# First attention: causal mask by a GpSimd selection behind the exponential, three weight buffers, value products one step later

### Which function is being tuned?

```python
qkv = jnp.einsum('bsd,ed->bse', x, w_qkv) + b_qkv        # 16 heads of 16
...
scores = jnp.einsum('bhqd,bhkd->bhqk', q, k) / math.sqrt(Hd)
causal = jnp.triu(jnp.full((S, S), -jnp.inf, dtype=scores.dtype), k=1)
scores = scores + causal[None, None]
attn = jax.nn.softmax(scores, axis=-1)
out = jnp.einsum('bhqk,bhkd->bhqd', attn, v)
out = jnp.transpose(out, (0, 2, 1, 3)).reshape(B, S, D)
return jnp.einsum('bsd,ed->bse', out, w_out) + b_out
```

### What does the change do?

The key-major mask product (L438) goes; the row-major one (L408) stays. Behind each exponential on the diagonal GpSimd sets the weights of masked pairs to zero in place, and the value products wait for that. The weights get three buffers in place of two, and value products run two steps behind the scores in place of one. The products that read the denominators (`sums`) are each split in two of 64 output partitions. The row that says when a group of queries has ended follows the new lag.

```diff
@@ -137,6 +137,7 @@
 GROUPS = HEADS // QUAD
 VROW = HD + 1
 PARTS = 3
+PROBS = 3
 TERMS = [(i, j) for i in range(PARTS) for j in range(PARTS - i)]
 SROWS = len(TERMS) * HD
 MROWS = slice(SROWS, SROWS + PARTS)
@@ -178,7 +179,7 @@
         negmax = sb("a0_negmax", [P, 2, QUAD * B * HALF, HALF, TPC])
         m_rest = sb("a0_m_rest", [P, 2, QUAD * B * HALF, TPC])
         m_part = sb("a0_m_part", [P, 2, QUAD * B * HALF, TPC, PARTS], BF16)
-        prob = sb("a0_prob", [P, 2, QUAD, CH])
+        prob = sb("a0_prob", [P, PROBS, QUAD, CH])
         o = sb("a0_o", [P, 2, CH])
         rden = sb("a0_rden", [P, 2, TPC, QUAD])
         xn_wide = xn[:, :, :].rearrange("p t d -> p (t d)").rearrange("p (c k) -> p c k", c=DC)
@@ -190,6 +191,7 @@
         bias_ready = core.sem("a0_bias_ready")
         ones_ready = core.sem("a0_ones_ready")
         o_zero = core.sem("a0_o_zero")
+        masked = core.sem("a0_masked")
         v_done = core.sem("a0_v_done")
         v_ready = core.sem("a0_v_ready")
         proj_done = core.sem("a0_proj_done")
@@ -229,6 +231,7 @@
         NS, NP, NR, NW, BEATS = len(steps), len(pieces), len(rounds), len(wides), 2 * len(steps)
         ALL_BEATS, ALL_PIECES, ALL_ROUNDS = GROUPS * BEATS, GROUPS * NP, GROUPS * NR
         LAG = 3
+        BEHIND = PROBS - 1
         FIRST = 2 * QUAD
 
         def from_query(h, kb):
@@ -256,9 +259,19 @@
 
         def ended_at(i):
 
-            if i % 2 == 0 or i < 2 or (i // 2 - 1) % NS not in last_step:
+            s = i // 2 - BEHIND
+            if i % 2 == 0 or s < 0 or s % NS not in last_step:
                 return None
-            return (i // 2 - 1) // NS * NW + last_step[(i // 2 - 1) % NS]
+            return s // NS * NW + last_step[s % NS]
+
+        def diagonal(s):
+
+            _, h, kb = steps[s % NS]
+            return kb >= h * TPC
+
+        def masks_to(s):
+
+            return 2 * len([k for k in range(s + 1) if diagonal(k)])
 
         def wides_done(r):
 
@@ -359,8 +372,24 @@
                     pool.wait_ge(m_step, at + 3)
                     pool.tensor_tensor(out[:, :, 2], left, out[:, :, 1], ALU.subtract).then_inc(m_ready, 1)
 
-                for r in range(ALL_ROUNDS):
+                def mask(i):
+
+                    s = i // 2
+                    _, h, kb = steps[s % NS]
+                    q0 = from_query(h, kb)
+                    at = prob[:, s % PROBS, i % 2 * 2:i % 2 * 2 + 2, q0:q0 + P]
+                    pool.wait_ge(exp_ready, i + 1)
+                    pool.affine_select(out=at, in_=at, compare_op=ALU.is_ge, fill=0.0, base=0, pattern=[[0, 2], [1, P]],
+                                       channel_multiplier=-1).then_inc(masked, 1)
+
+                cut = [r for r in range(ALL_ROUNDS) if r < FIRST - 1 or turn_beat[r] < LAG]
+                for r in cut:
                     split(r // NR, r % NR)
+                for i in range(ALL_BEATS):
+                    for r in turn_at(i + LAG):
+                        split(r // NR, r % NR)
+                    if diagonal(i // 2):
+                        mask(i)
 
             @block.tensor
             def _(pe):
@@ -430,12 +459,9 @@
                         pe.wait_ge(exp_ready, every - 1)
                     for e in range(2):
                         j, bank = i % 2 * 2 + e, ST_BANK + every % 2 * 2 + e
-                        diagonal = kb >= h * TPC
                         mm = pe.matmul(ps[:, bank, q0:CH], k_stack[0:MROWS.stop, g % 2, j, b * S + kb * P:b * S + (kb + 1) * P],
                                        q_stack[0:MROWS.stop, g % 2, j, b * S + h * CH + q0:b * S + (h + 1) * CH],
-                                       start=True, stop=not diagonal)
-                        if diagonal:
-                            mm = pe.matmul(ps[:, bank, q0:q0 + P], cmask[:, :], identb[:, :], start=False, stop=True)
+                                       start=True, stop=True)
                     mm.then_inc(st_done, 1)
 
                 def weigh(every, e):
@@ -444,12 +470,15 @@
                     b, h, kb = steps[s]
                     half = (CH - from_query(h, kb)) // 2
                     at = slice(CH - (2 - e) * half, CH - (1 - e) * half)
-                    pe.wait_ge(exp_ready, 2 * every + 2)
+                    if e == 0:
+                        pe.wait_ge(exp_ready, 2 * every + 2)
+                        if diagonal(every):
+                            pe.wait_ge(masked, masks_to(every))
                     if kb + e == 0 and g * NW + wides.index((b, h)) >= 1:
                         pe.wait_ge(o_ready, g * NW + wides.index((b, h)))
                     for j in range(QUAD):
                         mm = pe.matmul(ps[32 * j:32 * j + VROW, O_BANK, at], v[:, b * TPB + kb, g * QUAD + j, :],
-                                       prob[:, every % 2, j, at], start=kb + e == 0,
+                                       prob[:, every % PROBS, j, at], start=kb + e == 0,
                                        stop=kb == (h + 1) * TPC - 1, skip_group_check=True)
                     if e == 1:
                         mm.then_inc(pv_done, 1)
@@ -459,8 +488,10 @@
                     pe.wait_ge(o_ready, w + 1)
                     pe.wait_ge(side_read, side_of["sums", w])
                     for i in range(TPC):
-                        mm = pe.matmul(ps[:, SIDE_BANK, i * QUAD:(i + 1) * QUAD], o[:, w % 2, i * P:(i + 1) * P], den_of[:, :],
-                                       start=True, stop=True)
+                        for k in range(2):
+                            at = i * P + k * (P // 2)
+                            mm = pe.matmul(ps[k * (P // 2):(k + 1) * (P // 2), SIDE_BANK, i * QUAD:(i + 1) * QUAD],
+                                           o[:, w % 2, at:at + P // 2], den_of[:, :], start=True, stop=True)
                     mm.then_inc(side_done, 1)
 
                 def shares(w):
@@ -481,8 +512,8 @@
                     turned_scores(i)
                     for k in pieces_at(i)[:1]:
                         piece(k)
-                    if i >= 2:
-                        weigh(i // 2 - 1, i % 2)
+                    if i >= 2 * BEHIND:
+                        weigh(i // 2 - BEHIND, i % 2)
                     for k in pieces_at(i)[1:]:
                         piece(k)
                     for r in turn_at(i):
@@ -491,8 +522,9 @@
                         sums(ended_at(i - 2))
                     if ended_at(i - 4) is not None:
                         shares(ended_at(i - 4))
-                for e in range(2):
-                    weigh(GROUPS * NS - 1, e)
+                for k in range(BEHIND, 0, -1):
+                    for e in range(2):
+                        weigh(GROUPS * NS - k, e)
                 sums(GROUPS * NW - 1)
                 shares(GROUPS * NW - 1)
 
@@ -538,9 +570,9 @@
                     q0 = from_query(h, kb)
                     bank = ST_BANK + i % 2 * 2
                     act.wait_ge(st_done, i + 1)
-                    if s >= 2:
-                        act.wait_ge(pv_done, s - 1)
-                    act.activation(prob[:, s % 2, i % 2 * 2:i % 2 * 2 + 2, q0:CH], ps[:, bank:bank + 2, q0:CH],
+                    if s >= PROBS:
+                        act.wait_ge(pv_done, s - PROBS + 1)
+                    act.activation(prob[:, s % PROBS, i % 2 * 2:i % 2 * 2 + 2, q0:CH], ps[:, bank:bank + 2, q0:CH],
                                    ACT.Exp).then_inc(exp_ready, 1)
                     for r in turn_at(i):
                         maxima_in(r)
```

### What did one profiled run look like?

The page is one execution under the profiler, slowest core; times in us unless marked ns, Lnnn a source line. Parts: engine busy times, 40 slices in busy tenths (PEclk is TensorE's granted clock), DMA queues, the critical chain, the costliest instruction groups (busy, mean ns, idle before and its releaser), DMA issues. The chain is left out here.

```text
span 2374.4 us, 40450 instructions
## 1 busy us (share of the span) xinstructions
PE 1753.4 (74%) x14921; PEld 1226.5 (52%) x14921; DVE 1451.3 (61%) x3650; ACT 883.0 (37%) x1998; POOL 688.8 (29%) x801
## 2 busy tenths in 40 slices
PE   4599999987998336664397878888875497856662
PEld 2344444565776125654165657777764264535442
DVE  4476677341223569999786268888887864462222
ACT  2145655421222143333442145555541471442220
POOL 4211111014002426664631012222210401036884
PEclk9789999978999669998698865555556797867997
DMA  3611020072422112221001710000000100066856
GB/s 104 153 15 35 22 55 2 1 244 93 134 63 70 43 47 77 75 71 54 0 2 31 132 20 2 2 2 2 2 2 0 38 1 25 8 198 156 179 95 157
DMA packets 113247, 143.10 MB, mean 60 GB/s; under 512 B 36663, under 2 KB 93532, under 8 KB 112924
## 3 DMA queue, kind: packets, MB, share of 16 engines
q1 hardware_dynamic: 95516, 111.13, 16.8%
q0 software_dynamic: 15360, 27.28, 5.7%
q10 hardware_dynamic: 2176, 2.10, 0.3%
HBM read 97.42 MB, written 43.02 MB: 59 GB/s over the span
## 5 line engine op out<-in xcount | busy, mean ns | idle before, releaser
L577 DVE TENSOR_REDUCE a_negmax<-ps 128x1 f32<-128x512 f32 (+3 forms) x384 | 207.5, 556 | 82.7 <-PE ps L408 37.7
L543 ACT ACTIVATE a_prob<-ps 128x1024 f32<-128x1024 f32 (+1 forms) x192 | 155.4, 811 | 109.5 <-PE ps L438 71.2
L1228 POOL TENSOR_TENSOR s_drive<-s_size,s_b_wide 128x1024 f32<-128x1024 f32 x64 | 150.7, 2356 | 138.2 <-DVE s_h L1383 70.8
L1985 POOL TENSOR_TENSOR t_k_tok<-t_packed,t_head_w 128x256 f32<-128x256 f32 x128 | 77.4, 626 | 385.2 <-PE ps L2071 339.5
L1283 PE MATMUL ps<-ident,s_part 128*128 128x128 f32 x1024 | 130.3, 281 | 64.8 <-DVE s_part L1391 64.8
L1283 PEld LDWEIGHTS ps<-ident,s_part 128*128 128x128 f32 x1024 | 124.3, 195 | 75.4 <-DVE s_part L1391 70.7
L1383 DVE TENSOR_TENSOR_SCAN s_h<-ps,s_drive 128x1024 f32<-128x1024 f32 x64 | 146.6, 2290 | 2.6 <-POOL s_drive L1228 2.6
L2187 ACT ACTIVATE t_k_wide<-t_kT,t_row_head 128x64 f32<-128x64 f32 x512 | 127.9, 331 | 28.7 <-DVE t_qT L2303 28.7
L97 PE MATMUL ps<-ident,xn 128*128 128x128 f32 x224 | 45.6, 368 | 120.5 <-DVE xn L84 118.8
L405 PE MATMUL ps<-a_k_stack,a_q_stack 96*128 96x512 bf16 (+3 forms) x384 | 131.1, 345 | 4.6 <-DVE a_negmax L577 2.8
L1332 ACT ACTIVATE ps<-s_dt,s_a_neg 128x1024 f32<-128x1024 f32 x64 | 71.6, 1118 | 165.8 <-DVE s_h L1383 156.8
(11 more groups left out here) (471 smaller groups left out, 4357.7 us busy)
## 6 DMA issues: line engine op xcount, KB each, us to landing
s_b_wide<-s_b_rows SPq DMA_DIRECT2D x32, 512.0 KB, 3.7
m_w_gu<-L_ffn_gate_up SPq DMA_DIRECT2D x64, 192.0 KB, 3.5
a_parts<-a_part SPq DMA_DIRECT2D x48, 128.0 KB, 2.0
a_q_stack<-a_parts SPq DMA_DIRECT2D x96, 64.0 KB, 2.8
a_k_stack<-a_parts SPq DMA_DIRECT2D x96, 64.0 KB, 2.9
m_w_d<-L_ffn_down SPq DMA_DIRECT2D x64, 96.0 KB, 3.8
m_w<-L_ffn_w13T SPq DMA_DIRECT2D x2, 2728.0 KB
m_xe_rows<-m_zeros SPq DMA_DIRECT2D x13, 384.0 KB, 6.1
```

The lines of the kernel that those rows point to most:

```text
L543: act.activation(prob[:, s % 2, i % 2 * 2:i % 2 * 2 + 2, q0:CH], ps[:, bank:bank + 2, q0:CH], ACT.Exp).then_inc(exp_ready, 1)
L577: dve.tensor_reduce(negmax[:, g % 2, r, h, i:i + 1], ps[:, PIECE_BANK + every % 2, 0:w], AX.X, ALU.max, negate=True).then_inc(max_ready, 1)
L1228: pool.tensor_tensor(drive[:, s % 2, :], dtx[:, c, span(i)], b_wide[:, i % WIDE, :], ALU.mult).then_inc(drive_ready, 1)
```

### What were the times without the change?

| what | value |
|---|---|
| time, median of 3 runs | 2376.75 us (2375.14 to 2376.85) |
| the profiled execution: its own time, its span | 2376.08 us, 2374.4 us |
| PE, DVE, ACT, POOL busy in the whole span | 1753.4, 1451.3, 883.0, 688.8 us |
| the same in 300 to 340 us, inside the step loop | 39.23, 30.39, 20.95, 4.15 of 40 us |
| the same in 420 to 460 us, the loop's end | 37.42, 12.06, 24.09, 1.58 of 40 us |
| granted TensorE clock in those two stretches | 1.00, 0.96 of full speed |

### What was expected?

TensorE was taken to bound the first attention's step loop, busy 39.23 of 40 us. Sum: 2376.75 - 10 (mask) - 3 (later value products) + 2 (split) + 0.5 (last selection), about 2366 us, range 2357 to 2375 us.

### Faster or slower?

Run time went down by 0.55%.

| | before | after |
|---|---|---|
| time, median over all runs of the first comparison | 2374.76 us (6 runs) | 2363.02 us (6 runs, 2355.97 to 2364.61) |
| ratio of after to before | | 0.9945, 95% interval 0.9932 to 0.9959 |
| the profiled execution: time, span | 2376.08, 2374.4 us | 2362.5, 2360.8 us |
| first exponential to first product of the output projection ("the loop") | 129.95 to 458.75: 328.80 us | 129.56 to 445.98: 316.42 us |
| from there to the first gather of the mixture layer | 70.80 us | 70.36 us |

The kernel is faster by 11.7 us by the medians and 13.1 us by the ratio of the two kernels' times. Of the 13.6 us between the two spans, 12.4 lie in the loop. What follows the first attention is as long as before within 1 us.

The account below looks back on a forecast made before the run.

Parts of the forecast that it names:

- Mask products off TensorE: First attention's step loop: removing 256 mask products at 0.06 us frees 15.4 us on TensorE; two thirds, 10 us, arrives.
- Later value products: Stretch without maxima: later value products remove the wait for the exponential, 4.6 us of weight-load idle; 3 us gained.
- Denominators' products in two halves: Denominators' products, split in two halves of the columns: 16 times 0.1 us or so, giving 2 us back.
- GpSimd: 128 selections at 0.4 us each, 51 us in all, should not be waited for; the last adds 0.5 us at loop end.
- The forecast way to a slower kernel: Late GpSimd chain or selection over 1 us: TensorE waits 0.2 us in 128 beats, 26 us, near 2389 us; slower 0.07.

### Why was the prediction right in its size, and which terms were not?

In what follows, the loop is that of the first attention, from its first exponential to the first product of the output projection, and the stretch at full clock is its part from beat 16 to beat 191, where the granted clock is 1.00 in every trace.

The kernel went from 2374.8 to 2363.0 us, ratio 0.9945 (0.9932 to 0.9959), which is 13.1 us; 2366 us was forecast, with 2357 to 2375 us, a gain of 10.5 us. The main cause is the one named: TensorE bounds the step loop, and 256 mask products left its program, which took 8.1 us off the loop. Two other terms were wrong.

- **Mask products off TensorE, forecast 10 of 15.4 us.** Against a kernel that has the three buffers and the later value products but keeps the mask product, both with whole denominators' products, moving the mask took 8.1 us off the loop (331.00 to 322.94 us) and 9.0 us off the time by the ratios (1.0003 to 0.9965). The reasoning held, the part that came through was a little smaller. With VectorE's maxima shortened to 128 columns, the same move gave 12.6 us in a stretch where it gives 9.0 us with whole maxima, of 13.4 us possible (224 products of 0.06 us). So most of what is missing went where it was said to go, into waits for the maxima; TensorE's own idle for them rose from 2.6 to 6.1 us between 110 and 405 us.
- **Later value products, forecast 3 us. This step failed.** It took a wait of the weight loads for the exponential, 4.6 us in 405 to 460 us, for time on the path. Three buffers and the later value products alone cut the waits of this kind from 7.6 to 2.7 us over the loop (0.7 us of them behind 405 us), yet gave 292.19 against 292.16 us in the stretch at full clock, and a time of 1.0003 (0.9993 to 1.0013). The wait had been hidden under running products: TensorE's own idle for it was 0.3 us in the kernel before. In the changed kernel it is 1.0 us behind 405 us, but 10.0 us over the loop, and 9.3 us without the selections. With maxima over 128 columns it rose alike when the mask was moved (2.9 to 9.7 us), and there 12.6 of 13.4 us arrived, so it cost little there too. That the later value products make room for the selection is the likely use of them; how the selection does without was not tried.
- **Denominators' products in two halves, forecast to cost 2 us. This step failed in its sign.** It took each of the 16 groups of these products to last 0.1 us or so longer. The split alone, in the kernel before, took 3.5 us off the loop and 4.7 us off the time (0.9980, 0.9971 to 0.9990); undoing it in the changed kernel gave 0.9965 in place of 0.9945, and 2.7 us more in the stretch at full clock. A group of these products takes 0.56 us in place of 0.86 us, and 0.09 us of that is lost again ahead of its first product. That the two halves, in different columns of the array, work side by side fits this but was not separated from their shorter weight loads. The trace of before had a hint: products into 32 partitions each, the four heads in turn, ran 32 starts in 1.08 us, where these had 8 starts in 1.00 us.
- **GpSimd, forecast 0.4 us for a selection, off the path, 0.5 us at the end.** A selection took 0.409 us, TensorE's products idled for it 0.5 us in two waits between 110 and 460 us, and without selections the loop was 0.84 us shorter. The forecast way to a slower kernel, a late chain of maximum, split and selection, did not come about. (Its 26 us on top of the forecast 2366 us would have ended near 2392 us, not 2389.)

In the stretch at full clock the steps from the kernel before to the changed one add up: nothing for buffers and later value products, 9.0 us for the mask, 2.7 us for the split, 11.7 us in all. In the whole loop 8.1 us for the mask and 3.5 us for the split, 11.6 us, stand against 12.4 us between the two traces; the rest, 0.8 us, is within what the first beats move by (31 or 33.5 us, by the clock). A forecast of 10 + 3 - 2 - 0.5 = 10.5 us and a result of 8 + 0 + 3.5 = 11.5 us are close by luck: 3 us that did not come and a split that gave 3.5 us in place of costing 2 us, with a mask term 1 to 2 us too large.

What stays open: in the two traces without the later value products the granted clock rose from 0.50 to 1.00 at 136 us; in the four with them (and whole maxima) at 139, 140, 144 and 145 us, and in the last two the first 16 beats took 2.5 us more. Running the value products one step later leaves the first beats without value products, so it may cause this; but six traces, one of each kernel, don't settle it, and the executions of the last two traces were among the longer ones of their kernels (1.9 and 3.5 us above the medians). Open too is why the kernel without selections was 6.5 us faster by the medians, most of it behind the loop, where its granted clock was higher.

### What carries over to other kernels?

Price a product that leaves a busy TensorE by the distance between starts, here 0.06 us where 0.22 us is listed, and then ask who it waits for next: here a third of it did not arrive, and VectorE's maxima had most of that. An idle row of the weight loads is no such price, for it is hidden under products. And where a product writes many partitions but streams few columns (here 4), try to split it into halves of the output partitions; here that gave 3.5 us of the loop for a few lines. What the narrow products of the same trace take for one start is a first hint.

### What did the runs show of the hardware?

- Four float32 products with 128 output partitions and 4 columns each took 8 starts in 0.86 us, with weight loads of 0.19 us. Halved, they took 16 starts in 0.56 us, and the listed weight load fell to 0.14 us; the first of them started 0.15 us behind a bf16 product, in place of 0.06 us.
- GpSimd's selection with a condition on the index took 0.284 us for 128 float32 elements on each partition and 0.409 us for 256. 128 of them, working in place on SBUF that ScalarE writes and TensorE reads, slowed neither: an exponential of 1024 elements took 1.024 us before and 1.025 us after.
- In the six kernels with whole maxima the granted clock fell to 0.50 (1.2 GHz) at 111 to 114 us and was still there at the start of the loop (130 us), with TensorE listed as busy. It rose to 1.00 (2.4 GHz) between 135 and 146 us. Beats 0 to 16 of kernels with the later value products took 31 us where it rose at 139 or 140 us, and 33.5 us where it rose at 144 or 145 us. In the two with maxima over 128 columns it was 1.00 from 99 us on, and their loop began at 124 us.
